# Attention denominator: reciprocal by logarithm, exponential and one Newton step, in a macaron block on one core

## Chip, cores and metric

The kernel runs on one NeuronCore of a Trainium2 chip. The metric is the device time of one launch in microseconds (us), as the median of several runs.

## What is computed

Input x has 8 sequences of 512 tokens with 128 channels (4096 tokens). Three blocks follow each other, each on the layer norm of x: a feed-forward block with 8 experts (added with factor 0.5), an attention without softmax (a scan over time), and the same feed-forward block again. The reference of the attention, cut:

```
rkv = inputs @ W_rkv + b_rkv;  r, k, v = split(rkv)
r = sigmoid(r);  k = exp(k);  kv = k * v
u = scan(concat(kv, k), lam)            # y[t] = lam * y[t-1] + u[t], along the sequence
x = (u1 + gamma * kv) / (u2 + gamma * k + 1e-6) * r
out = x @ W_o + b_o
```

Each feed-forward block picks for each token the nearest of 8 centroids and runs that expert alone: up projection 128 to 512, a * silu(g), down projection 256 to 128.

## The kernel before

Five engines run one hand-ordered queue each, tied by semaphores. There are three stages: the first experts stage (39 tiles of 128 token rows, gathered by expert), the attention stage, and the second experts stage. At the end of the first, POOL gathers the experts' results back into token order with indirect DMAs (`gather_y`, four of 128 rows for each sequence). In the attention stage POOL also scatters rows to the second stage's lists (`scatter_rows`, four for each sequence), and in the last stage the results to the output (`scatter_out`).

The attention stage is one loop of 12 passes, i from 0 to 11, written out on every engine. One sequence is 128 channels (partitions) by 512 time steps (free dimension), so an elementwise step is one instruction on 128x512 fp32. In pass i several sequences are in flight, each in another step. s is i - 2, the sequence whose scan and gate are made in pass i.

- DVE, pass i: scan of k (L1159, writes `u_k`); first part of the row statistics of sequence i and i - 4 (L779 to L802, tiny instructions on 128x8) with, between them, kv (L1166, reads PSUM), the scan of kv (L1172), and for passes 3 to 6 the sum x + y of sequence i + 1 (L1137, needs `gather_y` of that sequence); from L802 on ACT can compute an inverse square root (`seed`, L609 and L610); then the attention output is added to x for sequence i - 3 (L1192, needs PE's `att_out`); then the second part of the statistics (L808 to L839, needs the seed), and last the RECIPROCAL of the denominator (L1208). Behind it, in passes 5, 7 and 9, `choose` (L860 to L871) finds the experts of two sequences. For the first two sequences (`DVE_SUMS` = 2) DVE also makes the numerator (L1181).
- ACT, pass i: `seed(i)`, `normalise_ffn(i-1)` (L739, from i = 5 on), `normalise(i)` (L723, four instructions, to i = 7; needs the statistics of this pass), `gamma_kv(i-2)` (L731, gamma * kv into `num`, from i = 4 on), `keys(i-1)` (L703 and L707, the exponentials), the copy of the transposed xa (L756), `keys_rest` (L712, L714), `transposed_copy`.
- POOL, pass i: `denominator(i-2)` (L512, L515: `den`, `den_r` = denominator times 1 + exp(-r)); `gather_y` for sequence i + 2 (four DMAs, to i = 5); `scatter_rows` of one sequence in passes 7, 8, 9; `gated(i-2)` (L524 adds `u_kv` to `num` where ACT made gamma * kv, L528 multiplies by `inv` into `gate_t`). After the loop the other five sequences are scattered.
- PE, pass i: `xa_transpose(i)`, `xn_transpose`, `project(i)` (L1394), the scores, `att_out(i-2)` (L1404 with `wo`, needs `gate_ready`).

The functions of the change and what calls them:

Of the kernel before, what the change touches and what calls it, by code (L numbers as in the profile page):

```python
# [30 lines left out]
ALU = mybir.AluOpType  # L31
ACT = mybir.ActivationFunctionType
AX = mybir.AxisListType

P = 128
B, L, D = 8, 512, 128
# [3 lines left out]
BT = L // P  # L40
SLOT_TILES = TILES + E - 1
FFNS = 2
LN_EPS, RMS_EPS, DEN_EPS = 1e-5, 1e-6, 1e-6

ROUND = 1.5 * 2.0 ** 23

# [53 lines left out]
def macaron(nc, x_in, w_rkv, b_rkv, w_o, b_o, nu_log, gamma_log, ffn_scale, centroids, up_w, down_w, out):  # L100
# [12 lines left out]
    with ExitStack() as ctx:  # L113
        def sb(name, shape, dt=F32):
            return ctx.enter_context(nc.sbuf_tensor(name, shape, dt))
# [4 lines left out]
        def sem(name):  # L120
            return ctx.enter_context(nc.semaphore(name))
# [22 lines left out]
        down_half = sb("down_half", [P, E * 2 * D])  # L144
        wrkv = sb("wrkv", [D, 3 * P])
        wo = sb("wo", [P, D])
        den_eps = sb("den_eps", [P, 1])
        bo_row = sb("bo_row", [1, BT * D])
        bo_hi = sb("bo_hi", [1, BT * D], F32R)
# [202 lines left out]
        num_ready = sem("num_ready")  # L352
        den_ready = sem("den_ready")
        inv_ready = sem("inv_ready")
        gate_ready = sem("gate_ready")
        att_done = sem("att_done")
        x1_ready = sem("x1_ready")
# [88 lines left out]
        def _(pool):  # L446
# [18 lines left out]
            step.mark(pool.iota(iota_j[:, :], [[0, 1]], base=0, channel_multiplier=1, **low))  # L465
            step.mark(pool.iota(offset[:, 0, :], [[REGION * P, E]], base=0, channel_multiplier=0, **low))
            step.after(step.mark(pool.memset(empty_row[:, :], 0.0)))
            pool.memset(empty_row[:, TOKEN:TOKEN + 1].bitcast(I32), TOKENS).then_inc(rows_filled, 1)
            for b in range(B):

# [29 lines left out]
            def scatter_out(j):  # L500

                pool.wait_ge(y_ready, SLOT_TILES + j + 1)
                token = slot_rows2[:, j, TOKEN:TOKEN + 1].bitcast(I32)
                pool.indirect_dma_start(out_rows, bass.IndirectOffsetOnAxis(ap=token, axis=0),  # L504
                                        out_buf(j), None, bounds_check=TOKENS - 1,
                                        oob_is_err=False).then_inc(out_stored, 16)

            def denominator(b):

                pool.wait_ge(u_k_ready, b + 1)  # L510
                pool.wait_ge(ex_ready, b + 1)
                step.after(step.mark(pool.tensor_tensor(den[:, :], u_k[:, b % 2, :], gk[:, b % 2, :], ALU.add)))  # L512
                if b >= 2:
                    pool.wait_ge(inv_ready, b - 1)
                pool.tensor_tensor(den_r[:, b % 2, :], den[:, :], ex_r1[:, b % 2, :], ALU.mult).then_inc(den_ready, 1)  # L515

            def gated(b):

                if b < DVE_SUMS:
                    pool.wait_ge(num_ready, b + 1)  # L520
                else:
                    pool.wait_ge(gkv_ready, b - DVE_SUMS + 1)
                    pool.wait_ge(u_kv_ready, b + 1)
                    step.after(step.mark(pool.tensor_tensor(num[:, b % 2, :], num[:, b % 2, :], u_kv[:, b % 2, :], ALU.add)))  # L524
                pool.wait_ge(inv_ready, b + 1)
                if b >= 2:
                    pool.wait_ge(att_done, b - 1)
                pool.tensor_tensor(gate_t[:, b % 2, :], num[:, b % 2, :], inv[:, b % 2, :], ALU.mult).then_inc(gate_ready, 1)  # L528

            pool.wait_ge(route_ready, 1)  # L530
            pool.wait_ge(xn_stored, 16 * B)
# [10 lines left out]
            for i in range(B + 2):  # L542
                if 2 <= i < B + 2:
                    denominator(i - 2)
                if i + Y_AHEAD < B:
                    for t in range(BT * (i + Y_AHEAD), BT * (i + Y_AHEAD + 1)):
                        gather_y(t)
                if i == 7:
                    pool.wait_ge(tokens_filled, 2)
                    scatter_rows(0)  # L550
                if i in (8, 9):
                    scatter_rows(i - 7)
                if 2 <= i < B + 2:
                    gated(i - 2)
            for b in range(3, B):
                scatter_rows(b)
            for j in range(SLOT_TILES):
# [4 lines left out]
        def _(act):  # L562
# [164 lines left out]
            def gamma_kv(b):  # L727
# [2 lines left out]
                    act.wait_ge(gate_ready, b - 1)  # L730
                nc.scalar.activation(num[:, b % 2, :], kv[:, :], ACT.Copy, scale=gamma[:, :]).then_inc(gkv_ready, 1)  # L731

            def normalise_ffn(i):
                if DEPTH <= i < DEPTH + B:
                    r = rows[i % 2]
                    act.wait_ge(rows_ready, ROW_GROUPS + i + 1)
                    b = i - DEPTH
                    for t in range(BT):
                        last = nc.scalar.activation(rows_out[:, BT * b + t, 0:D], x[:, BT * b + t, :], ACT.Identity,  # L739
                                                    bias=r["bias"][:, 2, t:t + 1], scale=r["val"][:, 2, t:t + 1])  # L740
                    last.then_inc(xn_act_ready, 1)

            for i in range(B + DEPTH):
                seed(ROW_GROUPS + i, rows[i % 2])
                if i > 0:
                    normalise_ffn(i - 1)
                normalise(i)
                if DVE_SUMS + 2 <= i < B + 2:
                    gamma_kv(i - 2)
                if 1 <= i <= B:  # L750
                    keys(i - 1)
                if i < B:
                    act.wait_ge(xa_transposed, i + 1)
                    if i >= 2:
                        act.wait_ge(rkv_done, 3 * (i - 1))
                    nc.scalar.copy(xa_t[:, i % 2, :], tr[0][:, :]).then_inc(xa_t_ready, 1)  # L756
                if 1 <= i <= B:
                    keys_rest(i - 1)
                if 3 <= i < B + 3:
                    transposed_copy(1, i - 3)  # L760
# [5 lines left out]
        def _(dve):  # L766
# [352 lines left out]
            first_room()  # L1119
            dve.wait_ge(attw_loaded, 16 * (2 + BT))  # L1120
            step.mark(v.tensor_copy(ones_r[:, :], ones_f[0:1, 0:P]))
            part = step.mark(v.tensor_copy(bo_hi[:, :], bo_row[:, :]))
            step.after(part)
            v.tensor_tensor(bo_lo[:, :], bo_row[:, :], bo_hi[:, :].bitcast(F32), ALU.subtract).then_inc(dve_setup, 1)
# [17 lines left out]
            for i in range(B + DEPTH):  # L1142
# [25 lines left out]
                if s is not None:  # L1168
                    dve.wait_ge(kv_ready, s + 1)
                    if s >= 2:  # L1170
                        dve.wait_ge(gate_ready, s - 1)
                    v.tensor_tensor_scan(u_kv[:, s % 2, :], lam_row[:, :], kv[:, :], 0.0, ALU.mult, ALU.add).then_inc(u_kv_ready, 1)  # L1172
                a = rows_3(r, a)
                next_moment()
# [27 lines left out]
                next_moment()  # L1202
                rows_9(r, BT * (i - DEPTH) if i >= DEPTH else None, a)
                if s is not None:
                    if s >= 2:
                        dve.wait_ge(gate_ready, s - 1)
                    dve.wait_ge(den_ready, s + 1)
                    v.reciprocal(inv[:, s % 2, :], den_r[:, s % 2, :]).then_inc(inv_ready, 1)  # L1208
                if i < 3:
                    attention_moments(i + 1, range(BT))  # L1210
                if i == 5:
# [10 lines left out]
        def _(pe):  # L1222
# [173 lines left out]
            def att_out(b):  # L1396
# [4 lines left out]
                mm(att_ps[:, :], ones_r[:, :], bo_lo[:, :], start=False, stop=False)  # L1401
                pe.wait_ge(gate_ready, b + 1)
                for t in range(BT):
                    last = mm(att_ps[:, t * D:(t + 1) * D], gate_t[:, b % 2, t * P:(t + 1) * P], wo[:, :], start=False, stop=t == BT - 1)  # L1404
                last.then_inc(att_done, 1)

            pe.wait_ge(attw_loaded, 16 * (2 + BT))
# [40 lines left out]
```

## Time and profile before

| | us |
|---|---|
| runs | 352.12, 353.41, 354.14 (median 353.41) |
| the profiled execution: its own time | 351.21 |
| its span, first to last instruction | 349.5 |
| busy: PE, DVE, POOL, ACT | 244.8, 237.7, 201.6, 185.3 |
| attention stage, about | 127 to 266 |

The span is what the views below show; 1.7 us of the execution's time lie outside it. Busy times overlap. An engine's idle time costs something only where another engine waits for what it does next.

### The profile page before, as it was taken

Reading aid. Unit: us, or ns where it says so; the run is one execution under the profiler, and the core shown is the slowest. Engines: PE = TensorE matmul, PEld = TensorE weight load, DVE = VectorE, ACT = ScalarE, POOL = GpSimd, SP = SyncE. Lnnn points to the kernel's source line nnn. Section 1 sums busy time; section 2 is a strip of 40 time slices with the busy share of each in tenths; the row PEclk is TensorE's granted clock in tenths of the full one; section 3 lists DMA queues with packets and bytes.
Section 4 is the critical chain, followed back from the end, with each engine's and each line's share of the span. In section 5 each row is a group of like instructions: output and inputs, shape, how many; then the busy total and the mean of one; then the engine's idle time right before and its main releaser. Section 6 shows DMA issues by size and latency. Waiting matters only on the chain.

```text
span 349.5 us, 5604 instructions
## 1 busy us (share of the span) xinstructions
PE 244.8 (70%) x1269; PEld 186.3 (53%) x1269; DVE 237.7 (68%) x755; ACT 185.3 (53%) x490; POOL 201.6 (58%) x211
## 2 busy tenths in 40 slices
PE   4990578999999085358358194673466788879992
PEld 3990446888888032225234153362343577768871
DVE  4867924556565268999999988999737254546551
ACT  2577117888776035515635546333216375768780
POOL 6440066566560578787785295688752645446556
PEclk9999999999999769567686765855555989989998
DMA  7893011332242111100000000001123334111100
GB/s 205 279 299 99 0 38 46 84 90 71 85 89 71 53 53 38 32 18 12 31 21 11 1 8 25 9 25 36 53 94 104 115 110 132 57 41 38 46 23 12
DMA packets 27880, 23.20 MB, mean 66 GB/s; under 512 B 4538, under 2 KB 24137, under 8 KB 27848
## 3 DMA queue, kind: packets, MB, share of 16 engines
q1 hardware_dynamic: 23304, 13.71, 13.4%
q0 software_dynamic: 4544, 9.12, 8.8%
q8 instruction: 13, 0.21, 0.2%
q14 instruction: 19, 0.16, 0.1%
HBM read 13.04 MB, written 10.23 MB: 67 GB/s over the span
## 4 chain that ended last, share of the span: by engine, by line
PE 42%; DVE 29%; issue 13%; ACT 7%; POOL 4%; another core or an unknown queue 3%; DMA 3%; SPq 0%; POOLq 0%; ACTq 0%; DVEq 0%
PE y_ps L1339 9%; PE up_ps L1312 6%; PE up_ps L1314 5%; PE up_ps L1313 5%; PE ht_ps L1328 4%; DVE down_raw L1208 4%; PE tr L1303 3%; DVE rows_stats L772 3%; POOL x_xn L496 2%; PE tr L1243 2%; DVE up_raw L1159 2%; ACT rows_mem L739 2%; PE up_ps L1257 2%; POOL out L504 1%
## 5 line engine op out<-in xcount | busy, mean ns | idle before, releaser
L1012 DVE TENSOR_TENSOR hid<-up_ps,silu 128x256 f32<-128x256 f32 x78 | 33.1, 424 | 47.1 <-ACT silu L626 27.8
L480 POOL DMA_INDIRECT gathered<-xn_scratch,src_tok x39 | 37.0, 949 | 44.6 <-DVE src_tok L994 22.8
L504 POOL DMA_INDIRECT out<-rows_mem,x_xn x36 | 35.4, 983 | 30.7 <-DVE rows_mem L1020 15.9
L1339 PEld LDWEIGHTS y_ps<-down_half,ht 128*128 128x128 f32 x312 | 45.8, 194 | 10.5 <-issue 5.7
L1339 PE MATMUL y_ps<-down_half,ht 128*128 x312 | 49.2, 281 | 0.7 <-DVE rows_mem L1020 0.3
L496 POOL DMA_INDIRECT x_xn<-y_scratch,pos_i x32 | 35.3, 1102 | 21.0 <-DMA y_scratch<-y_out 12.2
L1312 PE MATMUL up_ps<-up_hi,xt_hi 128*128 x78 | 39.8, 510 | 9.9 <-DVE xt_lo L1003 8.2
L618 ACT ACTIVATE xt_hi<-tr,cols 128x128 fp32r<-128x128 f32 x78 | 28.8, 370 | 26.4 <-PE tr L1303 24.5
L491 POOL DMA_INDIRECT slot_scratch<-rows_mem,pos x32 | 32.6, 1020 | 17.2 <-issue 8.9
L1003 DVE SCALAR_TENSOR_TENSOR xt_lo<-tr,cols,xt_hi 128x128 fp32r<-128x128 f32 x78 | 26.9, 346 | 20.9 <-ACT xt_hi L618 18.4
L609 ACT ACTIVATE rows_log<-rows_arg 128x12 f32<-128x12 f32 x12 | 2.5, 212 | 69.3 <-DVE rows_arg L802 47.8
L626 ACT ACTIVATE silu<-up_ps 128x256 f32<-128x256 f32 x78 | 30.4, 390 | 16.0 <-PE up_ps L1314 12.3
L633 ACT COPY ht<-ht_ps 128x256 f32<-128x256 f32 x78 | 29.3, 375 | 7.9 <-PE ht_ps L1328 6.5
L1313 PE MATMUL up_ps<-up_lo,xt_hi 128*128 x78 | 32.4, 415 | 0.0
L1314 PE MATMUL up_ps<-up_hi,xt_lo 128*128 x78 | 32.3, 414 | 0.0
L1384 PE MATMUL tr<-ident,xa 128*128 128x128 f32 x32 | 8.0, 397 | 34.2 <-ACT xa L723 33.5
L1328 PE MATMUL ht_ps<-ident,hid 128*128 128x128 f32 x156 | 30.3, 276 | 0.4 <-issue 0.4
L1208 DVE RECIPROCAL down_raw<-den_r 128x512 f32<-128x512 f32 x8 | 26.7, 3343 | 0.0
L1394 PE MATMUL up_ps<-xa_t,wrkv 128*128 128x512 f32 x32 | 23.5, 826 | 3.5 <-ACT xa_t L756 2.8
L1384 PEld LDWEIGHTS tr<-ident,xa 128*128 128x128 f32 x32 | 5.1, 197 | 37.7 <-ACT xa L723 36.1
L1312 PEld LDWEIGHTS up_ps<-up_hi,xt_hi 128*128 128x128 f32 x78 | 15.5, 199 | 16.2 <-issue 15.7
L1243 PE MATMUL tr<-ident,x_xn 128*128 128x128 f32 x64 | 17.1, 422 | 8.9 <-DVE x_xn L1192 8.6
(224 smaller groups left out, 612.5 us busy)
## 6 DMA issues: line engine op xcount, KB each, us to landing
x_xn<-slot_scratch SPq DMA_DIRECT2D x39, 72.0 KB, 1.7
y_scratch<-y_out SPq DMA_DIRECT2D x13, 192.0 KB
x_xn<-in_L_attn_inputs SPq DMA_DIRECT2D x8, 256.0 KB, 4.6
up_raw<-in_L_ffn_up_w SPq DMA_DIRECT2D x1, 2048.0 KB, 9.4
xn_scratch<-x_xn SPq DMA_DIRECT2D x8, 256.0 KB, 3.6
slot_scratch<-empty_row SPq DMA_DIRECT2D x9, 72.0 KB, 3.0
gathered<-xn_scratch,src_tok POOLq DMA_INDIRECT x39
out<-rows_mem,x_xn POOLq DMA_INDIRECT x36
```

The lines of the kernel that those rows point to most:

```text
L480: pool.indirect_dma_start(gathered[:, j % GATHER_BUFS, :], None, xn_dram, bass.IndirectOffsetOnAxis(ap=src_tok[:, j:j + 1], axis=0)).then_ ...
L491: pool.indirect_dma_start(slot_dram, bass.IndirectOffsetOnAxis(ap=pos2[:, t:t + 1], axis=0), rows_out[:, t, :], None).then_inc(scattered[g ...
L496: pool.indirect_dma_start(xn[:, t, :], None, y_dram, bass.IndirectOffsetOnAxis(ap=pos_i[:, t:t + 1], axis=0)).then_inc(y_gathered[t // BT] ...
L504: pool.indirect_dma_start(out_rows, bass.IndirectOffsetOnAxis(ap=token, axis=0), out_buf(j), None, bounds_check=TOKENS - 1, oob_is_err=Fal ...
L626: nc.scalar.activation(silu[:, n % 2, :], up_ps[n % 2][:, HID:2 * HID], ACT.Silu).then_inc(silu_ready, 1)
L1012: v.tensor_tensor(hid[:, n % HID_BUFS, :], up_ps[n % 2][:, 0:HID], silu[:, n % 2, :], ALU.mult).then_inc(hid_ready, 1)
L1208: v.reciprocal(inv[:, s % 2, :], den_r[:, s % 2, :]).then_inc(inv_ready, 1)
L1312: mm(up_ps[n % 2][:, :], h, up_hi[:, at], start=True, stop=False)
L1313: mm(up_ps[n % 2][:, :], h, up_lo[:, at], start=False, stop=False)
L1314: mm(up_ps[n % 2][:, :], lo, up_hi[:, at], start=False, stop=True).then_inc(up_done, 1)
L1328: last = nc.tensor.transpose(ht_ps[n % 2][:, c * P:(c + 1) * P], hid[:, n % HID_BUFS, c * P:(c + 1) * P], ident[:, :])
L1339: last = mm(y_ps[n % 2][:, 0:D], ht[:, n % HT_BUFS, c * P:(c + 1) * P], down_half[:, at], start=c == 0, stop=c == 1)
```

## The change

The RECIPROCAL on DVE goes. ACT computes exp(-ln(d)) of the denominator d = `den_r` (new function `inverse(i-2)`, at the head of its pass, ahead of `seed(i)`) into `inv`. One Newton step makes it exact enough: 1/d is about y * (2 - d * y). DVE computes min(d, 3e38) * y into `den_r`; POOL multiplies the numerator by y (`scaled`, in place in `num`); DVE then computes (d * y - 2) * (num * y) into `gate_t`. The sign is turned by a negated `wo`. POOL's function `scaled(i-2)` stands right behind `denominator(i-2)` and ahead of the gathers and scatters, where `gated(i-2)` had stood behind them. Apart from that the bound of `scatter_out`'s tokens is put in a register once.

```diff
             def denominator(b):
...
                 if b >= 2:
-                    pool.wait_ge(inv_ready, b - 1)
+                    pool.wait_ge(gate_ready, b - 1)
...
-            def gated(b):
+            def scaled(b):
...
                 pool.wait_ge(inv_ready, b + 1)
-                if b >= 2:
-                    pool.wait_ge(att_done, b - 1)
-                pool.tensor_tensor(gate_t[:, b % 2, :], num[:, b % 2, :], inv[:, b % 2, :], ALU.mult).then_inc(gate_ready, 1)
+                pool.tensor_tensor(num[:, b % 2, :], num[:, b % 2, :], inv[:, b % 2, :], ALU.mult).then_inc(scaled_ready, 1)
...
                 if 2 <= i < B + 2:
                     denominator(i - 2)
+                    scaled(i - 2)
...
-                if 2 <= i < B + 2:
-                    gated(i - 2)
...
+            def inverse(b):
+
+                act.wait_ge(den_ready, b + 1)
+                if b >= 2:
+                    act.wait_ge(gate_ready, b - 1)
+                step.after(step.mark(nc.scalar.activation(inv[:, b % 2, :], den_r[:, b % 2, :], ACT.Ln)))
+                nc.scalar.activation(inv[:, b % 2, :], inv[:, b % 2, :], ACT.Exp, scale=-1.0).then_inc(inv_ready, 1)
...
             for i in range(B + DEPTH):
+                if 2 <= i < B + 2:
+                    inverse(i - 2)
                 seed(ROW_GROUPS + i, rows[i % 2])
...
+            step.mark(v.tensor_scalar(wo_neg[:, :], wo[:, :], -1.0, None, ALU.mult))
...
                 if s is not None:
+                    dve.wait_ge(inv_ready, s + 1)
+                    step.after(step.mark(v.scalar_tensor_tensor(den_r[:, s % 2, :], den_r[:, s % 2, :], LARGEST, inv[:, s % 2, :],
+                                                                ALU.min, ALU.mult)))
+                    dve.wait_ge(scaled_ready, s + 1)
                     if s >= 2:
-                        dve.wait_ge(gate_ready, s - 1)
-                    dve.wait_ge(den_ready, s + 1)
-                    v.reciprocal(inv[:, s % 2, :], den_r[:, s % 2, :]).then_inc(inv_ready, 1)
+                        dve.wait_ge(att_done, s - 1)
+                    v.scalar_tensor_tensor(gate_t[:, s % 2, :], den_r[:, s % 2, :], 2.0, num[:, s % 2, :],
+                                           ALU.subtract, ALU.mult).then_inc(gate_ready, 1)
```

The scan of kv on DVE now waits for `scaled_ready(s-1)` in place of `gate_ready(s-1)`, `att_out` multiplies by `wo_neg`, and `scatter_out` passes `last_token` (a register made once with `pool.to_reg`) as `bounds_check`.

## Rows read from the trace of the kernel before

**Rows 1.** Busy by stretch: stretch, length, PE, PEld, DVE, ACT, POOL, PEclk, DMA
```profile
181.00:199.00 18.00, 8.02 (x41) 4.87 (x41) 17.69 (x61) 9.86 (x24) 8.31 (x7) 0.72 0.04 12
```

**Rows 2.** Waits in 127 to 265 us: total, times, longest
```profile
POOL num L524 <- ACT num L731: 13.4, 4, 6.9
```

**Rows 3.** DVE in order of time, pass 4: start, duration
```profile
159.88 1.16 DVE L1159 TENSOR_TENSOR_SCAN up_raw<-lam_row,up_raw 128x512 f32<-128x512 f32 x1
160.96 1.18 DVE L779 TENSOR_TENSOR rows_mean<-rows_stats 128x8 f32<-128x8 f32 x1
...
165.94 0.68 DVE L1137 TENSOR_TENSOR x_xn<-x_xn 128x512 f32<-128x512 f32 x1
...
167.80 0.17 DVE L808 TENSOR_TENSOR rows_tmp<-rows_val 128x12 f32<-128x12 f32 x1
...
169.68 3.34 DVE L1208 RECIPROCAL down_raw<-den_r 128x512 f32<-128x512 f32 x1
172.94 1.46 DVE L1159 TENSOR_TENSOR_SCAN up_raw<-lam_row,up_raw 128x512 f32<-128x512 f32 x1
```

**Rows 4.** ACT in order of time, pass 4
```profile
167.31 0.21 ACT L609 ACTIVATE rows_log<-rows_arg 128x12 f32<-128x12 f32 x1 [5.43 <-DVE rows_arg L802]
...
169.71 1.65 ACT L723 ACTIVATE xa<-x_xn,rows_bias,rows_val 128x128 f32<-128x128 f32 x4 [1.95 <-DVE rows_bias L835]
171.26 0.71 ACT L731 ACTIVATE num<-kv,gamma 128x512 f32<-128x512 f32 x1
171.88 0.67 ACT L703 ACTIVATE up_raw<-up_ps,cols 128x512 f32<-128x512 f32 x1
```

**Rows 5.** POOL in order of time, passes 4 to 6
```profile
169.56 0.94 POOL L496 DMA_INDIRECT x_xn<-y_scratch,pos_i  x1 [0.30 <-issue]
172.05 1.27 POOL L524 TENSOR_TENSOR num<-num,u_kv 128x512 f32<-128x512 f32 x1 [1.54 <-ACT num L731]
...
186.75 1.28 POOL L528 TENSOR_TENSOR down_raw<-num,down_raw 128x512 f32<-128x512 f32 x1
...
191.51 2.21 POOL L515 TENSOR_TENSOR den_r<-den,up_raw 128x512 f32<-128x512 f32 x1
```

**Rows 6.** DVE in order of time, passes 5 and 6
```profile
183.03 3.34 DVE L1208 RECIPROCAL down_raw<-den_r 128x512 f32<-128x512 f32 x1
...
187.17 0.94 DVE L867 TENSOR_TENSOR code<-score,best 128x64 f32<-128x64 f32 x1
...
188.84 1.22 DVE L1159 TENSOR_TENSOR_SCAN up_raw<-lam_row,up_raw 128x512 f32<-128x512 f32 x1
...
193.68 0.68 DVE L1137 TENSOR_TENSOR x_xn<-x_xn 128x512 f32<-128x512 f32 x1
...
198.30 3.34 DVE L1208 RECIPROCAL down_raw<-den_r 128x512 f32<-128x512 f32 x1
```

**Rows 7.** DVE elsewhere: the numerator of sequence 1, and passes 7 to 9
```profile
153.67 0.73 DVE L1181 SCALAR_TENSOR_TENSOR num<-kv,gamma,u_kv 128x512 f32<-128x512 f32 x1
...
211.19 0.69 DVE L1192 TENSOR_TENSOR x_xn<-x_xn,ht_ps 128x512 f32<-128x512 f32 x1 [2.80 <-PE ht_ps L1404]
...
219.36 1.22 DVE L1159 TENSOR_TENSOR_SCAN up_raw<-lam_row,up_raw 128x512 f32<-128x512 f32 x1
...
227.87 3.34 DVE L1208 RECIPROCAL down_raw<-den_r 128x512 f32<-128x512 f32 x1
...
231.13 1.16 DVE L1159 TENSOR_TENSOR_SCAN up_raw<-lam_row,up_raw 128x512 f32<-128x512 f32 x1
...
240.00 3.34 DVE L1208 RECIPROCAL down_raw<-den_r 128x512 f32<-128x512 f32 x1
```

**Rows 8.** ACT in pass 8: gamma * kv without `normalise` ahead of it
```profile
226.62 0.70 ACT L731 ACTIVATE num<-kv,gamma 128x512 f32<-128x512 f32 x1
```

**Rows 9.** PE: projection pairs at the higher and the lower clock
```profile
176.33 1.02 PE L1394 MATMUL up_ps<-xa_t,wrkv 128*128 128x512 f32 x2
...
204.13 1.91 PE L1394 MATMUL ht_ps<-xa_t,wrkv 128*128 128x512 f32 x2
```

More of the change, by code:

```diff
@@ L43 @@
 LN_EPS, RMS_EPS, DEN_EPS = 1e-5, 1e-6, 1e-6
+LARGEST = 3.0e38
 ROUND = 1.5 * 2.0 ** 23
@@ L146, in macaron @@
         wo = sb("wo", [P, D])
+        wo_neg = sb("wo_neg", [P, D])
         den_eps = sb("den_eps", [P, 1])
@@ L354, in macaron @@
         inv_ready = sem("inv_ready")
+        scaled_ready = sem("scaled_ready")
         gate_ready = sem("gate_ready")
@@ L467, in _ @@
             step.after(step.mark(pool.memset(empty_row[:, :], 0.0)))
+            last_token = pool.to_reg(TOKENS - 1)
             pool.memset(empty_row[:, TOKEN:TOKEN + 1].bitcast(I32), TOKENS).then_inc(rows_filled, 1)
@@ L504, in scatter_out @@
                 pool.indirect_dma_start(out_rows, bass.IndirectOffsetOnAxis(ap=token, axis=0),
-                                        out_buf(j), None, bounds_check=TOKENS - 1,
+                                        out_buf(j), None, bounds_check=last_token,
                                         oob_is_err=False).then_inc(out_stored, 16)
@@ L1170, in _ @@
                     if s >= 2:
-                        dve.wait_ge(gate_ready, s - 1)
+                        dve.wait_ge(scaled_ready, s - 1)
                     v.tensor_tensor_scan(u_kv[:, s % 2, :], lam_row[:, :], kv[:, :], 0.0, ALU.mult, ALU.add).then_inc(u_kv_ready, 1)
@@ L1204, in _ @@
                 if s is not None:
+                    dve.wait_ge(inv_ready, s + 1)
+                    step.after(step.mark(v.scalar_tensor_tensor(den_r[:, s % 2, :], den_r[:, s % 2, :], LARGEST, inv[:, s % 2, :],
+                                                                ALU.min, ALU.mult)))
+                    dve.wait_ge(scaled_ready, s + 1)
                     if s >= 2:
-                        dve.wait_ge(gate_ready, s - 1)
-                    dve.wait_ge(den_ready, s + 1)
-                    v.reciprocal(inv[:, s % 2, :], den_r[:, s % 2, :]).then_inc(inv_ready, 1)
+                        dve.wait_ge(att_done, s - 1)
+                    v.scalar_tensor_tensor(gate_t[:, s % 2, :], den_r[:, s % 2, :], 2.0, num[:, s % 2, :],
+                                           ALU.subtract, ALU.mult).then_inc(gate_ready, 1)
                 if i < 3:
@@ L1403, in att_out @@
                 for t in range(BT):
-                    last = mm(att_ps[:, t * D:(t + 1) * D], gate_t[:, b % 2, t * P:(t + 1) * P], wo[:, :], start=False, stop=t == BT - 1)
+                    last = mm(att_ps[:, t * D:(t + 1) * D], gate_t[:, b % 2, t * P:(t + 1) * P], wo_neg[:, :], start=False, stop=t == BT - 1)
                 last.then_inc(att_done, 1)
```

## The prediction, on record before the changed kernel was run

> **What bounds the kernel now.** I read the page first: over the whole span PE is busy 70% and DVE 68%, so neither decides alone and the stage must be looked at. The change lies in the attention stage, so next came busy time by stretch there [rows 1]: in 18.0 us DVE is busy 17.69, while PE, ACT and POOL stand at 8.0, 9.9 and 8.3. DVE is the bound of this stage. DVE's order of time then gives the length of a pass. I use two landmarks. A is the start of the scan L1159. T is the start of the RECIPROCAL, the moment at which the row statistics are out. In pass 4 A is 159.88, T is 169.68 and the next A 172.94 [rows 3]: 9.8 us up to T and a tail of 3.26 behind it. Last the waits, and here the reader is to look twice: POOL's addition to the numerator (L524) waited 13.4 us, in four cases, for ACT's gamma * kv [rows 2]. Today that wait is free, because DVE does not wait for POOL's product in the same pass. In the changed kernel it does.
>
> **The tail behind T, passes 4 to 7.** Removed: 3.26 us of DVE. Added: two SCALAR_TENSOR_TENSOR on 128x512 fp32 from SBUF; the same form takes 0.73 [rows 7]; two make 1.4, since instructions on DVE overlap a little. If nothing else counted, each pass would win 1.9. But the second one waits for `scaled`, POOL's num + u_kv and num * y, and this needs gamma * kv, which stands on ACT behind `normalise(i)`, which starts only at T. In rows: ACT's four normalisations start at 169.71, gamma * kv at 171.26 and takes 0.71 [rows 4]; POOL's addition starts at 172.05 = T + 2.4 and takes 1.27; the product follows after about 0.08 and takes 1.28 where nothing collides [rows 5]: ready at T + 5.0. DVE then needs 0.05 and 0.7, so the next A is T + 5.75. The tail grows from 3.26 to 5.75, by 2.5 us, in each of passes 4 to 7. The first Newton instruction fits into the wait. Queued behind the waiting instruction is all of DVE's next pass, and for that wait ACT's seed, PE's transposes and POOL's denominator.
>
> **What the move gives back.** POOL's product (L528) used to run beside the next pass's scan and statistics. L779, on 8 elements a partition, took 1.18 us then, L808 on 12 elements took 0.17 [rows 3]. From A to L1137 pass 4 took 6.06 us and pass 6, where POOL had nothing to multiply at A, 4.84 [rows 3, 6]. So passes 4, 5, 7 and 9 win 1.2 each up to T. L867 in `choose` took 0.94 under the same product [rows 6]; at 0.25, between L808's time and its own share of elements, the three `choose` win 0.7 each (1.0 in pass 9, estimated). The Trainium skill (GPSIMD Engine Reference, Key points) says that POOL shares its SBUF interfaces with VectorE and contends with instructions in a two-port mode or with two SBUF inputs. The trace agrees by the 1.18 of L779; were the 1.2 not given back, the sum would be 4.8 worse.
>
> **ACT.** Ln and Exp on 128x512: the nearest row is L703 at 0.67 [rows 4]. One behind the other, with the wait between: 1.4 us (bounds 1.1 and 1.8). ACT stood idle 5.43 ahead of `seed` [rows 4], so they are free if the denominator comes in time. With POOL free at A, `den_r` lands at 193.72 = A + 4.9 [rows 5, 6], the inverse at A + 6.3, and the seed in pass 6 moves by some 0.1, which L1192 between covers. No table load is due: the seed already is an Ln and an Exp 0.24 apart in this stage. If the cover is gone, every microsecond of a late inverse is one of a late seed.
>
> **POOL, the second cost.** `scaled` now stands ahead of the gathers and scatters, so these start at T + 5.1, which is 0.65 ahead of the next A. A gather takes 0.94 and 0.30 to the next [rows 5], four of them 4.9 with their start: POOL is free at A + 4.2, and the next denominator, which it could take at A + 1.15, begins 3.1 late. `den_r` lands at A + 6.9, the inverse at A + 8.3, and `seed(i)` is queued behind it on ACT: its result comes at A + 8.75, where DVE wants it at A + 6.7 (L808 came 7.9 behind A in pass 4 [rows 3], less 1.2). DVE stalls for some 2 us. From there to T it is 1.85. This holds in pass 5 (behind the gathers of pass 4) and in pass 9; in 6 and 8 `choose` gives POOL 1.85 us in between, and 0.6 and 1.5 are left. The gathered rows themselves may land as late as A + 6.9 without a further cost, because the seed holds DVE anyway; the last gather starts at A + 3.1. Beyond 3.7 us of flight each one would count.
>
> **The sum**, as the shift of each A. Passes 2 and 3: DVE wins 1.9 each, but inverse and product fall among the statistics there (0.7 to 1.3 lost each), and the keys' exponential comes at T + 2.4 or later, so A of pass 4 stays: 0. Pass 4: - 1.2 + 2.5, shift 1.3. Pass 5: 10.1 up to T before [rows 3, 6], now 10.6: + 0.5 + 2.5 - 0.7, shift 3.7. Pass 6: + 0.6 + 2.5, shift 6.8. Pass 7: before, L1192 waited 2.80 for PE and came at 211.19, 12.9 behind T of pass 6 [rows 6, 7]; PE's chain counts from T, so DVE's longer tail eats that wait: - 2.5, + 2.5 - 0.7, shift 6.0 (rounded). Pass 8: 8.5 up to T before [rows 7], now 10.0: + 1.5. Here gamma * kv comes without `normalise`, at 226.62 before [rows 8], now behind the late seed; product and DVE end 3.9 behind T: + 0.6, shift 8.1. Pass 9: 8.9 before [rows 7], 10.6 now: + 1.8, tail + 0.6, `choose` - 1.0, shift 9.5. Behind it DVE's statistics, `place` and the tile lists stay the first thing that the second experts stage waits for, and POOL's scatters shift by 7 and stay under it: the 9.5 reaches the end.
>
> At nothing I book `wo_neg`, one small DVE instruction while DVE waits for the gathers ahead of pass 0 (0.2 without that cover), and the bound in a register: the row's gathers have the same gap of 0.30 without a bound, so at most 0.03 for each of the last few scatters.
>
> Against the profiled execution: 349.5 + 9.5 = 359.0 of span, 360.7 with the 1.7 outside. That execution lay 2.2 below the median of the runs shown, so I add to the median: 353.4 + 9.5 = **362.9 us**.
>
> **Rivals.** *Only the tail* (0.09). If POOL's later work were still in time for the seed, the tails would give + 10, and collisions (3.6), PE's wait (2.5), `choose` (2.4) and the tails of passes 8 and 9 (0.8) would give back 9: 354.4. For it: my lateness is a chain of estimates. Against: the queue orders are fixed, and 4.9 us of DMAs ahead of the denominator are rows.
> *DVE gets its 1.9 us* (0.07, the other sign). If gamma * kv were there before T, POOL's product would be ready and the tail 1.4. Even so the next scan needs the keys' exponential, which ends at 171.88 + 0.67 = T + 2.9 [rows 4]: 0.4 each in passes 4 to 7, 1.9 each in 8 and 9, 4.8 from collisions, 10 less, 343 us. It decides from the point where POOL's product ends before T + 0.7; the rows have it at T + 5.0, and [rows 2] speak against it.
> *PE's clock* (0.12). The granted clock is 0.72 in the stretch [rows 1], a mixture of 2.4 and 1.2 GHz; a projection pair takes 1.02 at the one and 1.91 at the other [rows 9]. Longer passes leave PE emptier. If all of it falls to the lower level, PE's chain from T to L1192 (12.9 in pass 6) becomes about 13.8, while DVE now wants it at T + 5.75 + 6.1 = T + 11.9: up to 2 us in a pass, partly under the seed's wait, 1.5 in four passes, 6 more: 369 us.
> *The forecast* (0.72): 356 to 367.
>
> By the Trainium skill (ScalarE: Activation LUTs, What ACT_TABLE_LOAD costs) an ACTIVATE with immediate scale and bias takes 186 ns + 0.833 ns an element, an estimate by the page of 0.61 for Ln or Exp here. L703 at 0.67 has a pointer for its bias and agrees roughly; by the page the inverse would end 0.1 earlier, the sum 0.3 lower.
>
> **Numbers.** Range for 8 in 10: 355 to 369, from just above the tail-only case up to the clock case. A change of under 0.5% (1.8 us) can hardly be told from none. Slower: forecast, clock and part of tail-only, 0.87. Same 0.06, faster 0.07.
>
> **What would show it.** In the profile after: no RECIPROCAL; two DVE instructions in its place, the second with 4.3 us of idle ahead of it, released by POOL's product, in passes 4 to 7; L779 at 0.15 to 0.2 in every pass; idle ahead of L808 released by ACT's seed in passes 5 and 9; the first tile of the second experts stage about 9.5 later, and the stages before and after of unchanged length. I am wrong if the second Newton instruction doesn't wait, or if the denominator of pass 5 starts before A + 2.

## The result and the profile after

The changed kernel takes 370.8 us (median of 10 runs, 368.7 to 374.0) against 352.4 for the kernel before (median of 10, 350.3 to 354.1): ratio 1.052, 95% interval 1.048 to 1.056. It is slower, as forecast, but by 18.4 us where 9.5 were forecast, and its time lies above the range. The profiled execution took 372.3 us with a span of 369.2, 19.7 more than before. The times in this text are medians of all runs and the ratios use the fast executions alone, so that the two do not always match (`att_out` early in the kernel before and the last four scatters alone have slow executions among theirs, and their profiles are of slow ones). The first part of its page:

```profile
span 369.2 us, 5599 instructions
PE 248.4 (67%) x1269; PEld 189.0 (51%) x1269; DVE 215.5 (58%) x764; ACT 194.5 (53%) x506; POOL 201.6 (55%) x211
```

DVE's busy time fell by 22 us and the kernel became 18 slower. Where the 19.7 us went is read from busy time by stretch. The stretches run from the scan of pass 4 (A) to that of pass 7, on to the last instruction of `choose` in the loop's pass 9, and on to the same instruction in pass 11; the last stretch I call the drain. The columns are stretch, length, PE, PEld, DVE, ACT, POOL, PEclk, DMA, GB/s. Before:

```profile
159.88:201.56 41.68, 24.22 (x107) 15.52 (x106) 41.30 (x108) 20.74 (x47) 26.80 (x20) 0.75 0.04 13
201.56:245.99 44.43, 28.00 (x118) 19.29 (x116) 40.73 (x100) 18.36 (x42) 33.87 (x27) 0.62 0.06 21
245.99:264.41 18.42, 9.87 (x47) 6.53 (x47) 10.52 (x67) 5.82 (x17) 10.54 (x11) 0.50 0.25 81
```

and after:

```profile
160.05:212.59 52.54, 28.58 (x114) 17.76 (x113) 31.60 (x110) 27.40 (x58) 28.96 (x22) 0.69 0.05 13
212.59:260.86 48.27, 26.22 (x114) 18.59 (x112) 30.22 (x103) 19.45 (x43) 29.02 (x22) 0.61 0.04 14
260.86:283.32 22.46, 9.88 (x47) 6.53 (x47) 10.65 (x66) 6.26 (x18) 13.98 (x15) 0.58 0.21 70
```

Passes 4 to 6 grew by 10.9 us (forecast 6.8), passes 7 to 9 by 3.8 (2.7), the drain by 4.0 (0). Up to pass 4 the two differ by 0.2 and behind the drain by 0.8. (A of pass 2 came 1.4 later than before, and passes 2 and 3 gave 1.3 of it back. In all the profiles of this text that A lies anywhere from 134.3 to 140.6, so I do not put its place down to the change.) In passes 4 to 9 DVE's work fell from 82.0 to 61.8 us, and the time rose from 86.1 to 100.8: DVE was all but full before, and now it stands idle 39 us. What it waits for (waits in the attention stage: total, times, longest):

```profile
ACT down_raw L739 <- POOL den_r L519: 50.6, 8, 8.8
...
POOL num L528 <- ACT num L732: 34.2, 6, 7.0
DVE down_raw L1223 <- issue: 23.1, 6, 4.8
...
DVE x_xn L1149 <- DMA x_xn<-y_scratch,pos_i: 8.0, 4, 3.5
...
DVE rows_tmp L819 <- ACT rows_val L611: 6.3, 4, 4.5
...
DVE x_xn L1204 <- PE ht_ps L1420: 4.5, 4, 1.9
```

L1223 is the second Newton instruction. "issue" stands where the profile names no releaser. That the wait is for POOL's product is read from the times (the product ends at 175.40 below, L1223 starts at 175.85) and from the second experiment, where the wait goes. [rows 2] had POOL waiting 13.4 us for gamma * kv; now it waits 34.2, and DVE behind it 23.1. In order of time, the end of pass 4 and pass 5 on DVE (the rows of before are [rows 3]):

```profile
167.92 0.69 DVE L1204 TENSOR_TENSOR x_xn<-x_xn,ht_ps 128x512 f32<-128x512 f32 x1 [1.36 <-PE ht_ps L1420]
...
170.40 0.68 DVE L1218 SCALAR_TENSOR_TENSOR den_r<-den_r,down_raw 128x512 f32<-128x512 f32 x1
175.85 0.69 DVE L1223 SCALAR_TENSOR_TENSOR down_raw<-den_r,num 128x512 f32<-128x512 f32 x1 [4.76 <-issue]
176.46 1.22 DVE L1171 TENSOR_TENSOR_SCAN up_raw<-lam_row,up_raw 128x512 f32<-128x512 f32 x1
177.59 0.15 DVE L790 TENSOR_TENSOR rows_mean<-rows_stats 128x8 f32<-128x8 f32 x1
...
183.39 1.63 DVE L1149 TENSOR_TENSOR x_xn<-x_xn 128x512 f32<-128x512 f32 x1 [3.49 <-DMA x_xn<-y_scratch,pos_i]
...
185.53 0.14 DVE L813 SCALAR_TENSOR_TENSOR rows_arg<-rows_arg,rows_var 128x4 f32<-128x4 f32 x1
```

On POOL (before: [rows 5]), from the addition that waits for ACT, through the product and the four gathers, to the denominator of pass 5:

```profile
172.78 1.27 POOL L528 TENSOR_TENSOR num<-num,u_kv 128x512 f32<-128x512 f32 x1 [6.50 <-ACT num L732]
174.13 1.27 POOL L530 TENSOR_TENSOR num<-num,down_raw 128x512 f32<-128x512 f32 x1
175.55 0.99 POOL L500 DMA_INDIRECT x_xn<-y_scratch,pos_i  x1
176.84 1.58 POOL L500 DMA_INDIRECT x_xn<-y_scratch,pos_i  x1 [0.31 <-issue]
178.73 1.86 POOL L500 DMA_INDIRECT x_xn<-y_scratch,pos_i  x1 [0.30 <-issue]
180.90 0.94 POOL L500 DMA_INDIRECT x_xn<-y_scratch,pos_i  x1 [0.31 <-issue]
181.86 1.27 POOL L516 TENSOR_TENSOR den<-up_raw 128x512 f32<-128x512 f32 x1
183.21 1.26 POOL L519 TENSOR_TENSOR den_r<-den,up_raw 128x512 f32<-128x512 f32 x1
```

And on ACT (before: [rows 4]), where Ln and Exp wait for that denominator:

```profile
184.50 0.63 ACT L739 ACTIVATE down_raw<-den_r 128x512 f32<-128x512 f32 x1 [8.48 <-POOL den_r L519]
185.16 0.63 ACT L740 ACTIVATE down_raw<-down_raw 128x512 f32<-128x512 f32 x1
185.70 0.21 ACT L610 ACTIVATE rows_log<-rows_arg 128x12 f32<-128x12 f32 x1
```

From A to the next A (pass 9: to the last instruction of `choose`), in us, with the forecast's growth beside the measured one:

| pass | before | after | grew by | forecast |
|---|---|---|---|---|
| 4 | 13.06 | 16.41 | 3.35 | 1.3 |
| 5 | 15.90 | 19.18 | 3.3 | 2.4 |
| 6 | 12.72 | 16.95 | 4.2 | 3.1 |
| 7 | 17.80 | 17.13 | -0.7 | -0.8 |
| 8 | 11.77 | 14.05 | 2.3 | 2.1 |
| 9 | 14.86 | 17.09 | 2.2 | 1.4 |

### The profile page after: what moved, and what is told of

It is laid out like the page before. It is cut to its first block, busy times and chain, and to the rows that moved or that the text cites. A ratio compares the mean times of both kernels' runs of the same rounds, so it can differ in the third digit from the quotient of the medians.

```text
span 369.2 us, 5599 instructions
## 1 busy us (share of the span) xinstructions
PE 248.4 (67%) x1269; PEld 189.0 (51%) x1269; DVE 215.5 (58%) x764; ACT 194.5 (53%) x506; POOL 201.6 (55%) x211
## 4 chain that ended last, share of the span: by engine, by line
PE 39%; issue 20%; POOL 16%; DVE 10%; ACT 7%; another core or an unknown queue 4%; DMA 3%; SPq 0%; ACTq 0%; POOLq 0%
PE y_ps L1355 9%; POOL x_xn L500 6%; PE up_ps L1328 6%; PE up_ps L1330 4%; PE up_ps L1329 4%; PE ht_ps L1344 4%; PE tr L1319 3%; POOL den_r L519 2%; POOL den L516 2%; POOL slot_scratch L495 2%; PE tr L1259 2%; PE up_ps L1273 2%; POOL num L528 1%; PE tr L1286 1%
## 5 line engine op out<-in xcount | busy, mean ns | idle before, releaser
L1355 PEld LDWEIGHTS y_ps<-down_half,ht 128*128 128x128 f32 x312 | 46.8, 199 | 11.8 <-issue 7.1
L1355 PE MATMUL y_ps<-down_half,ht 128*128 x312 | 50.8, 288 | 2.1 <-DVE rows_mem L1031 2.0
L1328 PE MATMUL up_ps<-up_hi,xt_hi 128*128 x78 | 40.0, 513 | 11.4 <-DVE xt_lo L1014 9.8
L500 POOL DMA_INDIRECT x_xn<-y_scratch,pos_i x32 | 36.2, 1132 | 21.0 <-DMA y_scratch<-y_out 12.2
L495 POOL DMA_INDIRECT slot_scratch<-rows_mem,pos x32 | 34.4, 1074 | 16.6 <-issue 9.0
L1014 DVE SCALAR_TENSOR_TENSOR xt_lo<-tr,cols,xt_hi 128x128 fp32r<-128x128 f32 x78 | 26.9, 347 | 21.9 <-ACT xt_hi L619 17.1
L739 ACT ACTIVATE down_raw<-den_r 128x512 f32<-128x512 f32 x8 | 5.0, 630 | 50.6 <-POOL den_r L519 50.6
L1410 PE MATMUL up_ps<-xa_t,wrkv 128*128 128x512 f32 x32 | 24.9, 870 | 3.3 <-ACT xa_t L767 2.4
L528 POOL TENSOR_TENSOR num<-num,u_kv 128x512 f32<-128x512 f32 x6 | 7.7, 1282 | 34.2 <-ACT num L732 34.2
```

What stands on the lines that cost most here:

```text
L495: pool.indirect_dma_start(slot_dram, bass.IndirectOffsetOnAxis(ap=pos2[:, t:t + 1], axis=0), rows_out[:, t, :], None).then_inc(scattered[g ...
L500: pool.indirect_dma_start(xn[:, t, :], None, y_dram, bass.IndirectOffsetOnAxis(ap=pos_i[:, t:t + 1], axis=0)).then_inc(y_gathered[t // BT] ...
L1328: mm(up_ps[n % 2][:, :], h, up_hi[:, at], start=True, stop=False)
L1355: last = mm(y_ps[n % 2][:, 0:D], ht[:, n % HT_BUFS, c * P:(c + 1) * P], down_half[:, at], start=c == 0, stop=c == 1)
```

## Experiments

The chips differ (the kernel before took 354.7 to 359.3 us as the median in the four groups of runs), so each ratio is to runs of the kernel before on the same chip, and only ratios and stretches are compared from one group to another. "Stretches" are passes 4 to 6, passes 7 to 9 and the drain, of the profiled execution. Two debts are at issue. The first: POOL's product waits for gamma * kv behind ACT's `normalise`. The second: `scaled` stands ahead of POOL's gathers and scatters.

**The second debt alone undone.** `scaled(i-2)` goes behind the DMAs, where `gated` had been.

```diff
                     denominator(i - 2)
-                    scaled(i - 2)
...
+                if 2 <= i < B + 2:
+                    scaled(i - 2)
             for b in range(3, B):
```

> POOL's scaled(i-2) goes back behind the gathers and scatters, where gated had stood; all else as in the changed kernel. Theory (the place on POOL is what I under-priced: gathers held up, rows landing late, denominator and with it the seed late): the DMA waits ahead of L1149 (8.0 us in 4 cases) and the seed waits ahead of L819 (6.3 us) go, DVE's wait ahead of the second Newton instruction stays at 4.4 us, and the kernel takes 355 to 359 us, 12 to 15 less than the changed one. Rival (the wait for gamma * kv behind normalise carries all of it): no less than 368 us. Rival (the loss of 3.6 us behind pass 9 is a chance of the one profiled execution, not of the order): then the drain, from L790 of pass 10 to the first up matmul, is near 21 us here as in the kernel before; if it belongs to the order of POOL's queue, too; only a cause in ACT's or DVE's new instructions would keep it at 24.5.

Measured: 364.6 us, ratio 1.016 (1.007 to 1.024).

```profile
165.69:212.94 47.25, 28.52 (x109) 17.06 (x108) 32.17 (x111) 26.58 (x57) 26.52 (x20) 0.72 0.05 12
212.94:257.20 44.26, 24.81 (x114) 17.80 (x112) 30.53 (x102) 19.45 (x43) 32.05 (x26) 0.65 0.06 22
257.20:274.69 17.49, 9.64 (x46) 6.53 (x47) 10.42 (x66) 6.20 (x18) 10.12 (x11) 0.50 0.26 77
```

Against the changed kernel's stretches this is 5.3, 4.0 and 5.0 us less. The order on POOL costs some 14 us of the profiled time, and a third of that is paid in the drain, where the forecast had nothing.

**The first debt alone undone.** gamma * kv goes to the head of ACT's pass.

```diff
             for i in range(B + DEPTH):
+                if DVE_SUMS + 2 <= i < B + 2:
+                    gamma_kv(i - 2)
                 if 2 <= i < B + 2:
                     inverse(i - 2)
...
                 normalise(i)
-                if DVE_SUMS + 2 <= i < B + 2:
-                    gamma_kv(i - 2)
```

> ACT makes gamma * kv at the head of its pass, ahead of the inverse, so that it no longer waits for normalise; POOL's order stays as changed (scaled ahead of the gathers). Theory (both costs come from scaled waiting for gamma * kv): scaled ends about 9.6 behind A and so near T, DVE's idle ahead of the second Newton instruction falls from 4.4 to under 1 us, gathers start 3 us earlier against the next A, and the pass is set by PE's chain (10.3 from T to L1204, 2.3 on to T, 12.7 in all, where the kernel before takes 13.0): 349 to 354 us. Rival (DVE alone sets the pass, PE's chain gives way): 11 us a pass, 340 to 345 us. Rival (place on POOL alone): 360 us or more.

Measured: 354.2 us, ratio 0.987 (0.979 to 0.995), stretches 40.90, 38.72, 20.80. One moved ACTIVATE makes the changed kernel slightly faster than the one before. DVE in pass 4:

```profile
174.30 0.68 DVE L1218 SCALAR_TENSOR_TENSOR den_r<-den_r,down_raw 128x512 f32<-128x512 f32 x1
175.01 0.69 DVE L1223 SCALAR_TENSOR_TENSOR down_raw<-den_r,num 128x512 f32<-128x512 f32 x1
176.59 1.23 DVE L1171 TENSOR_TENSOR_SCAN up_raw<-lam_row,up_raw 128x512 f32<-128x512 f32 x1 [0.89 <-ACT up_raw L704]
```

The 4.76 us are gone; next in line is the keys' exponential, as the rival "DVE gets its 1.9 us" had it. With the product early, POOL's DMAs start earlier too, so this edit also lightens the second debt. In passes 4 to 9 DVE is now busy 73.2 of 79.6 us, against 61.8 of 100.8: the idle time is nearly gone, but about as many instructions (212 against 213) take 11.4 us more.

**Both undone**, with the two edits together.

> Both edits: gamma * kv ahead of the inverse on ACT, scaled behind the gathers on POOL. Theory: POOL is through with the gathers at A + 10.4, then add and product take 2.6 more, T + 4.4 with T at A + 8.6; the tail in passes with gathers is hardly shorter than with scaled late alone, 5.1 us, in the others 2.4: 352 to 357 us, between the two single edits or at the lower of them. Rival (the two repairs are independent and add up): 345 us or less.

Measured: 363.7 us, ratio 1.011 (1.002 to 1.020), stretches 42.90, 47.99, 17.43. That is slower than was expected. The two do not add. With gamma * kv early, `scaled` ahead of the DMAs is the better order: passes 4 to 9 take 79.6 us that way and 90.9 here, in part because behind the DMAs the product comes late for the second Newton instruction of its pass, which waits 3.3 to 3.6 us in passes 4, 5 and 9. Most of the difference, 9.3 us, lies in passes 7 to 9. In 7 and 8 (3.3 us longer each) the long waits are DVE's 4.21 for `att_out` and 3.29 ahead of the first instruction of `place` (L905 there); what makes those late was not tested.

**Is the late seed the cost?** `seed(i)` goes ahead of `inverse(i-2)`.

```diff
             for i in range(B + DEPTH):
+                seed(ROW_GROUPS + i, rows[i % 2])
                 if 2 <= i < B + 2:
                     inverse(i - 2)
-                seed(ROW_GROUPS + i, rows[i % 2])
```

> ACT runs seed(i) ahead of inverse(i-2); all else as changed. This takes away only the queueing of the seed behind the inverse. Prediction's step (the late seed is what the late denominator costs, 2 us in pass 5, 0.6, 1.5 and 3 in passes 6, 8, 9): the wait ahead of L819 goes and the kernel takes 364 to 367 us. Rival (late gathered rows hold passes 5 and 6, the seed only 8 and 9): 1 to 5 us less, 366 to 370, and L1149's waits for the gathers stay at 8 us.

Measured: 381.0 us, ratio 1.062 (1.053 to 1.072), above both expectations; stretches 53.42, 47.43, 22.59: passes 4 to 9 take 100.85 us where the changed kernel takes 100.81. Taking the seed out from behind the inverse gives nothing back in all. In passes 5 and 6 the waits of L1149 for gathered rows stay (3.56 and 2.32 us), and the seed's argument is made behind L1149. In pass 9 the wait for the seed goes, but the first Newton instruction then waits 0.57 us for the inverse and the second 4.20 instead of 2.56: 16.7 us for 17.1. So the seed's place is not a cost of its own; the late denominator is. Passes 2 and 3 lost 2 us, with a new wait of L1149 for rows in pass 3 (2.24).

**The changed kernel again, and the bound in a register.** The first is the changed kernel with nothing edited, in another group of runs; the second takes `last_token` back to a number.

```diff
-            last_token = pool.to_reg(TOKENS - 1)
...
-                                        out_buf(j), None, bounds_check=last_token,
+                                        out_buf(j), None, bounds_check=TOKENS - 1,
```

> The changed kernel as it is, beside the others and in a second profile. It tells whether the parts of the loss that I did not forecast return: the 1.4 us that pass 2 starts later and the 3.6 us more of the drain (from L790 of pass 10 to the first up matmul 24.5 us, before 21.0). If they belong to the kernel, they return within 0.5 us; if they are of the execution, the drain is anywhere from 20 to 25. The ratio to the kernel before should be 1.05 again; the kernels of the first batch ran where the kernel before took 359 us, the changed one where it took 352, and only ratios or stretches within one profile compare.

> The changed kernel with bounds_check=TOKENS - 1 in each scatter_out again, so without the register made once. Prediction's step: nothing, at most 0.03 us for each of the last few scatters. Expected 1.045 to 1.055, as the changed kernel. Rival: the register instructions in front of each scatter_out lie on the chain of the second experts stage; then 1 us or more slower than changed.

Measured: 373.7 us, ratio 1.049 (1.040 to 1.058), stretches 52.53, 48.24, 22.67; and 370.9 us, 1.045 (1.038 to 1.052), stretches 53.22, 46.99, 22.55. Both intervals overlap the changed kernel's 1.048 to 1.056. The register costs and gains nothing that can be measured, and the long drain returns in both.

**PE's output earlier.** On top of the early gamma * kv, PE's `att_out(i-2)` goes ahead of `project(i)`.

```diff
                     xn_transpose(1, i - 3)
+                if 2 <= i < B + 2:
+                    att_out(i - 2)
                 if i < B:
...
                     ranks2(2)
-                if 2 <= i < B + 2:
-                    att_out(i - 2)
```

> As e2 (gamma * kv ahead of the inverse), and PE's att_out(i-2) moved ahead of project(i). In e2 T to T took 13 us although DVE's tail was 2.3, and L1204 waited for att_out in three passes (0.4 to 2.6). Theory (PE's chain is the next bound): those waits go and the kernel is 1.5 to 4 us faster than e2, ratio to before 0.975 to 0.983. Rival (POOL's and DVE's collisions inside the pass are what e2 pays: L1149, L808 and L819 held by POOL's product and denominator): no change against e2, 0.985 to 0.99. Rival (project now waits for the gate, ACT's keys come late): slower than e2.

Measured: 350.9 us, ratio 0.984 (0.973 to 0.995), stretches 41.15, 37.65, 20.96: 1.1 us less in passes 7 to 9 at most, not to be told from the early gamma * kv alone.

**The product on DVE.** On top of that, num * y goes from POOL to DVE as a third instruction; POOL only adds.

```diff
-                pool.tensor_tensor(num[:, b % 2, :], num[:, b % 2, :], inv[:, b % 2, :], ALU.mult).then_inc(scaled_ready, 1)
...
+                    v.tensor_tensor(gate_t[:, s % 2, :], gate_t[:, s % 2, :], inv[:, s % 2, :], ALU.mult).then_inc(gate_ready, 1)
```

> As e6, and the product with y moves from POOL to DVE as a third instruction (gate = ((d y) - 2) num, then times y); POOL keeps the addition alone. Cost: one 128x512 product, 0.67 us on DVE in each pass. Gain: 1.27 us of POOL less in front of the gathers and no collision of that product with DVE's statistics (up to 1.2 us). If collisions and POOL's lateness are the bound in e6, 0.5 us a pass faster, 0.965 to 0.975; if DVE's own work is, 0.67 us a pass slower than e6, 0.99.

Measured: 346.5 us, ratio 0.974 (0.964 to 0.984), stretches 38.68, 37.29, 19.46. DVE does 0.69 us more a pass, POOL 1.27 less, and passes 4 to 6 are 2.5 us shorter in all.

**The same moves without the change.** First `att_out` early in the kernel before; then `att_out` and gamma * kv early, with the RECIPROCAL kept. The edits are those shown above, made in the kernel before.

> The kernel before with att_out(i-2) ahead of project(i), nothing else. A control for e6: there L1192 waited for PE only once (2.8 us in pass 7). But gate_ready comes at T + 5.4 there, so project(i) would wait for it about 1.2 us longer than for xa_t. Expected: same or up to 1% slower; if it is over 1% faster, e6's gain isn't the change's.

> The kernel before, RECIPROCAL kept, with gamma * kv ahead of the seed on ACT and att_out ahead of project on PE: the two moves that helped the changed kernel. It asks whether the gain of e6 and e7 (0.984, 0.974) is the new reciprocal's or the moves'. Theory: POOL's wait for gamma * kv was free here, since DVE did not wait for the product; so as with att_out early alone, 0.99 to 1.00. Rival (POOL freed earlier helps by itself): 0.98 or less.

Measured: 358.7 us, ratio 0.995 (0.988 to 1.002); and 350.8 us, 0.989 (0.983 to 0.995), stretches 42.49, 41.80, 18.56. So the moves alone bring the old kernel about 1%, slightly more than was expected. Like for like, with both moves and the product on POOL, the old reciprocal stands at 0.989 and the new one at 0.984, with intervals that overlap.

**Which DMAs stretch the drain?** `scaled` behind the gathers or behind the scatters alone. First ahead of the gathers (passes 2 to 6 as in the changed kernel), behind the scatters (passes 7 to 9); then the other way round:

```diff
                     denominator(i - 2)
-                    scaled(i - 2)
+                    if i >= 7:
+                        scaled(i - 2)
...
+                if 2 <= i < 7:
+                    scaled(i - 2)
                 if i == 7:
```

> The changed kernel with scaled behind the scatters in passes 7 to 9, and ahead of the gathers in passes 2 to 6 as changed. It splits the cost of the place on POOL. Theory (two separate debts: the gathers' one is paid in passes 4 to 6 by late rows, the scatters' one in passes 8 and 9 and in the drain, where four scatters more must run): from A of pass 4 to A of pass 7 52.5 us as in the changed kernel, from there to the last choose of the loop 44.3 (changed: 48.3), drain from there to the choose of pass 11 17.5 to 18.5 (changed: 22.5). Ratio 1.025 to 1.03. Rival (the drain's length is set by something else in the changed queues, ACT's or DVE's): drain stays at 22 us, ratio 1.037 or more.

> The mirror: scaled behind the gathers in passes 2 to 6, ahead of the scatters in passes 7 to 9 as changed. Theory: A of pass 4 to A of pass 7 47.3 us, no wait ahead of L1149 for rows, then 48.3 to the last choose of the loop and a drain of 22.5. Ratio 1.035 to 1.04. If the debts interact (a late pass 7 makes the scatters late too), this gains less or more than the difference between changed (1.05) and the other split.

Measured: 365.1 us, ratio 1.027 (1.020 to 1.033), stretches 53.18, 44.23, 17.59; and 368.0 us, 1.036 (1.030 to 1.042), stretches 46.84, 47.03, 22.46.

```profile
162.82:216.00 53.18, 29.82 (x115) 18.33 (x114) 31.48 (x110) 27.40 (x58) 29.00 (x22) 0.70 0.05 13
216.00:260.23 44.23, 24.66 (x114) 17.52 (x112) 30.43 (x103) 19.44 (x43) 32.02 (x26) 0.65 0.06 22
260.23:277.82 17.59, 9.88 (x47) 6.53 (x47) 10.64 (x67) 6.20 (x18) 10.09 (x11) 0.60 0.25 76
```

```profile
165.42:212.26 46.84, 27.59 (x109) 16.83 (x108) 32.21 (x111) 26.59 (x57) 26.50 (x20) 0.72 0.04 12
212.26:259.29 47.03, 24.36 (x114) 17.66 (x112) 30.26 (x103) 19.44 (x43) 29.06 (x22) 0.65 0.04 15
259.29:281.75 22.46, 9.87 (x47) 6.52 (x47) 10.54 (x67) 6.97 (x18) 14.00 (x15) 0.58 0.23 73
```

The outer stretches take the value of their own half: passes 4 to 6 hang on the gathers, the drain on the scatters. The POOL column shows the difference in the drain: 15 instructions and 14.0 us against 11 and 10.1.

**Only the last four scatters moved ahead.** In the changed kernel, `scaled` goes behind the scatters in pass 9 alone; then the same in the kernel with the product on DVE.

```diff
-                    scaled(i - 2)
+                    if i < 9:
+                        scaled(i - 2)
...
                     scatter_rows(i - 7)
+                if i == 9:
+                    scaled(i - 2)
```

> The changed kernel with scaled behind the four scatters in pass 9 alone. Theory (the number of scatters left behind the loop lengthens the drain): drain from the last choose of the loop to the choose of pass 11 17.5 to 18.5 us, all passes up to 8 as in the changed kernel, 4 to 5 us faster in all: ratio 1.03 to 1.04. Rival (the lateness of passes 7 and 8 does it): drain 21 to 22.5, ratio 1.045 to 1.05.

> e7 (gamma * kv and att_out early, product on DVE) with the addition behind the four scatters in pass 9 alone. There the drain was 19.5 us with 14 scatters left at its start. If fewer scatters shorten it: drain 17.5 to 18.5, but the addition comes later in pass 9 and DVE waits for it up to 2 us: ratio 0.968 to 0.976. If the pass loses more than the drain wins: over 0.98.

Measured: 368.2 us, ratio 1.037 (1.027 to 1.048), drain 17.28; and 342.1 us, 0.964 (0.956 to 0.973), stretches 38.69, 39.25, 17.04. The second is the best version found; its passes 7 to 9 give back 2.0 of the 2.4 that the drain wins.

```profile
161.46:200.15 38.69, 27.46 (x107) 17.81 (x106) 37.85 (x113) 25.15 (x54) 23.92 (x17) 0.72 0.05 15
200.15:239.40 39.25, 27.47 (x123) 19.54 (x122) 34.14 (x104) 22.73 (x48) 28.23 (x23) 0.67 0.07 25
239.40:256.44 17.04, 8.52 (x48) 6.05 (x46) 10.79 (x66) 5.99 (x17) 9.60 (x10) 0.50 0.26 80
```

The old reciprocal with the same early moves stands at 0.989 and this one at 0.964 of the kernel before on their chips, with intervals apart (part of that is the product on DVE and the scatters of pass 9, which the old form does not have). So the best version with the new reciprocal is faster than the best one with the old. How much of that is the reciprocal's own is not shown: like for like the two cannot be told apart, and the product on DVE was not tried with the RECIPROCAL kept.

## Why the prediction was right or wrong, point by point

The span grew by 10.2 us more than forecast. Of these 4.0 lie in the drain, 2.1 in pass 4, 0.9, 1.1 and 0.8 in passes 5, 6 and 9, 0.3 in passes 7 and 8, and 1.0 ahead of pass 4 and behind the drain.

**The tail behind T: right.** Forecast 5.75 us with 4.3 of idle ahead of the second Newton instruction. Passes 4 to 7 had 4.76, 4.40, 4.40 and 4.40 of idle and tails of 5.7 to 6.1, without `choose`. Shown by the second experiment, where the early gamma * kv takes the wait away and 11.6 us of passes 4 to 6 with it (that sum holds part of the second debt as well).

**What the move gives back: right in size, not in where it went.** L790, which was L779, takes 0.15 us at A, and the comparison in `choose` (L878) 0.22. But in pass 4 the 1.2 did not reach T, and this is the step that failed there: DVE came to the attention output early and waited 1.36 for PE (167.92, 10.25 behind T of pass 3). I had PE's chain of 12.9 bind in pass 7 alone; in pass 4 a shorter one binds as soon as DVE is quicker. Some 0.5 of it is PE's clock: from the transposes of xa to the end of `att_out` PE took 8.4 us there and 7.9 before, with the first two projection pairs at 2.07 and 1.33 instead of 1.87 and 1.02. So T came at A + 10.35 instead of A + 8.6, the tail was 0.3 longer, and pass 4 grew by 3.35 instead of 1.3. L802 and L808 still took 1.20 and 0.91 in that pass, beside POOL's denominator, which started at 162.61, released by ACT's exponential; the wait for PE covers this.

**ACT: right.** Ln and Exp take 0.63 each and no table is loaded. By the estimate from the Trainium skill (ScalarE: Activation LUTs, What ACT_TABLE_LOAD costs) they were to take 0.61; the rows agree within 0.02.

**"A gather takes 0.94 and 0.30 to the next, four of them 4.9": wrong, 6.3, and this is the step that failed in passes 5, 6 and 9.** Ahead of the denominator they run beside DVE's scans and two-input instructions and took 0.99, 1.58, 1.86 and 0.94. The four scatters ahead of pass 9's denominator took 6.0. The trace of before had a gather of 1.88 at 164.88 between others of 0.94, beside DVE's work of that pass, and I priced by the short ones. So in pass 5 POOL was free at A + 5.4 instead of A + 4.2, the inverse ended at A + 9.3 instead of 8.3, the seed's result came at A + 9.7 instead of 8.75, and T at A + 11.6 instead of 10.6. In pass 9 T came at A + 11.5 instead of 10.6.

**"The gathered rows themselves may land as late as A + 6.9 without a further cost, because the seed holds DVE anyway": close, but DVE waits in another place.** The last gather started at A + 4.4 instead of A + 3.1 and the rows were there at A + 6.93. The sum x + y stands ahead of the seed's arguments in DVE's order: it waited 3.49 and 2.15 us in passes 5 and 6, and the denominator beside it made it take 1.63 instead of 0.68 in pass 5. DVE then had no wait for the seed left in either pass. But the two paths end together: in pass 5 the seed's argument is out at 185.67 and the inverse ahead of the seed on ACT ends at 185.79; in pass 6 the two are 203.61 and 203.73. So late rows and late inverse hold the pass equally, both by POOL's DMAs. Earlier rows alone should give nothing back (no run shows that), and an earlier seed alone gave nothing back. The seed's wait is 0.52 in pass 8 and 4.50 in pass 9, where no rows are gathered any more:

```profile
253.56 0.17 DVE L819 TENSOR_TENSOR rows_tmp<-rows_val 128x12 f32<-128x12 f32 x1 [4.50 <-ACT rows_val L611]
```

**Passes 7 and 8: right** (-0.7 and 2.3 for -0.8 and 2.1), with PE's chain of 12.9 from T of pass 6 as before, and its wait of 2.80 [rows 7] down to 1.89.

**"POOL's scatters shift by 7 and stay under it: the 9.5 reaches the end": wrong, the largest single miss.** The drain grew by 4.0. The scatters shift so far that three of the four of pass 9 fall into the drain, which then holds 15 instead of 11, started 1.27 us apart. That they are the cause is shown by moving them and by their number: the drain is 22.5 to 22.7 us with 15 of them, 20.8 and 21.0 with 13, 19.5 with 12, and 17.0 to 18.7 with 10 or 11, even where pass 9 alone is edited. What ties the drain to them is visible only in part. In eleven of the sixteen profiles the last instruction of `choose` comes 4.0 to 4.6 us behind the end of the last of those scatters (changed: 283.32 against 279.10; `scaled` behind the DMAs: 274.69 against 270.56; before: 264.41 against 259.78). In the five with `att_out` early it comes 2.9 to 3.0 behind, and in these DVE's last instruction of the statistics (L850 in the changed kernel) starts 0.02 to 0.13 us behind that end. In the changed kernel, from 269.3 on, DVE's tiny instructions that depend on one another have 0.5 or 1.2 us between them, and one 3.00, for which the trace names only a "remote" releaser. Up to 269.2 the same kind of instructions follow each other at their usual pace beside the same scatters, so issuing them is not by itself what slows DVE.

```profile
280.82 0.17 DVE L850 TENSOR_TENSOR rows_mem<-alpha_a,alpha_b 128x4 f32<-128x4 f32 x1 [3.00 <-remote]
```

In the code L850 waits only for DVE's own step of alpha and beta, done 3 us earlier. How the scatters hold it stays open.

**The rivals.** Only the tail: fallen, late DMAs cost about as much as the tail. DVE gets its 1.9 us: fallen for this kernel, but its point of decision is exactly what the early gamma * kv reaches. PE's clock: its 369 lies near the measured time, but by luck. The granted clock was 0.69 and 0.61 in passes 4 to 6 and 7 to 9, against 0.75 and 0.62 before, and DVE waited for `att_out` in three of these passes: 1.36 in pass 4, of which the clock explains some 0.5, 1.89 in pass 7, less than before, and 0.72 in pass 9, ahead of the longer wait for the seed. Six more us are not there. The register at nothing: right; `wo_neg` was not tested by itself.

## What to carry to other kernels

Before work is taken off the bounding engine, ask in which pass each new input is produced and which queue stands ahead of its producer: here DVE got 20 us less work and 39 us of idle time, and moving one 0.7 us ACTIVATE out from behind a step that starts at the end of the pass left 6 of the 39. When a queue with indirect DMAs gets compute ahead of them, follow each DMA to its consumer and on past the loop's last pass: what no longer fits under the loop is paid behind it. Price a DMA issue by the row whose neighbours do what they will do in the new place, not by the shortest.

## What the runs showed of the hardware that was not expected

- A gather issued by POOL took 0.94 us alone and up to 1.88 beside DVE's scans and two-input instructions; POOL's sums took 1.9 instead of 1.27 there. It goes both ways: DVE's 128x512 addition took 1.63 instead of 0.68 beside POOL's.
- The time of the drain follows POOL's row scatters (10 to 15 of them in it, 1.27 us apart), though nothing in the code on DVE's path waits for them.
- DVE's RECIPROCAL of 128x512 takes 3.34 us [rows 3]; the pair Ln and Exp on ACT, 1.29 from start to end, and two DVE instructions of 0.69 take its place.
